# Moving one chunk in eight of the score weighting from GpSimd's add and VectorE's mask to VectorE's add and two ScalarE passes

## The chip, the cores and the metric

The kernel runs on one core of one Trainium2 chip. The metric is device time in microseconds (us) of one execution, the median of several runs. All arithmetic of the part that is changed is in fp32.

## The reference, cut to what matters

The model is a small vision tower of two layers. The change touches the product-key memory of the first layer (`_L0_ffn_ref`). For each of 769 tokens and each of 8 heads, two lists of 64 key scores are formed, the 16 best of each are taken, their 256 pairwise sums are formed and the 16 best of those are kept:

```
scores, idx = top_k(sim, 16)
index = idx0[..., :, None] + idx1[..., None, :] * 64
score = scores[0][..., :, None] + scores[1][..., None, :]
final_scores, pk_idx = top_k(score, 16)
final_scores = softmax(final_scores)
k = einsum('bnhk,bnhkd->bnhd', final_scores, keys_table[ind])
v = einsum('bnhk,bnhkd->bnhd', final_scores, values_table[ind])
```

The weighted sums k and v then feed an attention over 193 tokens of each of 4 images.

## The kernel before

The kernel gathers nothing. For each head it forms the weight of all 64 x 64 = 4096 sums for all tokens, with zero for those that are not among the 16 best, and multiplies this matrix with the key and value tables on TensorE. A head has 32 chunks of 128 sums (keys on the partitions, 770 token columns), so 8 heads have 256 chunks; `h` and `c` are the head and the chunk in the code. A per-token cut was subtracted from the first score list, so a sum is 0 or more exactly where it belongs to the 16 best.

One chunk goes through these steps:

- `spread` (SP): a DMA spreads two rows of the second score list over the partitions into `sp_sb`, a ring of 8 slots (`NS`).
- `add` (GpSimd, L540): `sp_sb` plus the first score list `s0r`, which ScalarE copied out of PSUM (`first_out`, L668). The result goes into `d_sb`, a ring of 4 slots (`ND`) inside the tensor `rings`.
- `exps` (ScalarE, L747): the exponential of the sum less 32, in two halves of 384 and 386 columns, into PSUM banks 0 and 1 (tensor `ps`), one bank for each half.
- `weigh` (VectorE, L1049), the mask pass: (sum >= 0) times the exponential, half by half, into `w_sb`, a ring of 4 slots (`NW`) in `rings`.
- `gather` (TensorE, L1382): the table chunk times `w_sb`, summed over the head's 32 chunks in banks 4 and 5.

The order is that of the code; every engine has one queue, and semaphores tie them. An exponential's half waits for the mask pass of the same half of the chunk before, because the two use the same PSUM bank. A mask half waits for its exponential. Between the chunks each engine does other work at fixed chunk numbers: VectorE picks the 16 best for the next heads (`prepare`, L937 to L1021) and does part of the attention of the head before (`attend`; `normed_kv` at chunk 0, L1058 to L1063), ScalarE does the softmax exponentials after chunks 8 and 24 (L722, L724) and copies (L714 on), TensorE does the attention's products and the transposes of the next scores (`turn_first`, chunks 24 and 25).

Of the kernel before, what the change touches and what calls it, by code (L numbers as in the profile page):

```python
# [19 lines left out]
ALU = mybir.AluOpType  # L20
ACT = mybir.ActivationFunctionType
# [20 lines left out]
H = 8  # L42
# [12 lines left out]
SPLIT = ((0, 384), (384, WIDE))  # L55
# [3 lines left out]
CH = 16  # L59
# [2 lines left out]
NTG = 2 * CH // GRP  # L62
ND, NW, NS = 4, 4, 8
PITCH = 1024

TOK_X, TOK_Z, TOK_H, TOK_U = range(4)
PK_ORDER = 1, 2, 3, 0
# [39 lines left out]
lnf_mean lnf_xc lnf_sq lnf_var lnf_std lnf_rinv x2_spread  # L107
pk_m pk_mc xz_ready unit_done unit_out first_done next_done cut_es z_done z_out z_stored z_in s0_done s0_out
s1_stored settled even_ready
sp0 sp1 sp2 sp3 sp4 sp5 sp6 sp7 dp_ready e_ready w_ready w_used acc0_done acc_read  # L110
tab0 tab1 tab2 tab3 tab4 tab5 tab6 tab7
timed_ready q_done q_ready qk_done sc_ready nm_ready p_exp pt_done pt_ready
vw_done vw_ready pv_done res_att rec_ready rq_turned res_out rq_zero
# [12 lines left out]
def tower(nc, xT, tokp, p64, p128, const, sel, pkw, table, wqo, fir, moe, moe_w, out):  # L126
    with ExitStack() as ctx:
# [142 lines left out]
        def settle(eng):  # L270

            eng.sem_inc(s.settled, 1)

        def nth(h, c):

            return h * 2 * CH + c + 1

        moew = part(s0t[:], [128, 5, E_ * D])
        xpad = part(s0t[:], [128, NB, FAR + T])
# [14 lines left out]
        pe = act = dve = None  # L294
# [74 lines left out]
        @block.sync  # L369
        def _(sp):  # L370
            for dst, src, done in (
                (x_sb[:], xT, s.in_x), (p64_sb[:], p64, s.in_p64), (tokp_sb[:], tokp, s.in_tokp), (pkw_sb[:], pkw, s.in_keys),
                (wqo_sb[:], wqo, s.in_wqo), (moe_sb[:], moe, s.in_moe), (fir_sb[:], fir, s.in_fir),
            ):
                sp.dma_start(dst, src).then_inc(done, 16)

            for g in range(NTG):
                sp.dma_start(tab_sb[:, g].rearrange("p c k -> p (c k)"), table[g].rearrange("(j i) c k -> i j (c k)", j=2)).then_inc(tab_in[g], 16)

            def store_second(p):  # L380

                sp.wait_ge(s.unit_out, SECOND_OUT[p])
                sp.dma_start(s1d[p, :, 0:WIDE], s1f[:, p]).then_inc(s.s1_stored, 16)

            def spread(h, c):

                sp.wait_ge(s.dp_ready, nth(h, c))
                if c == 0 and h % 2 == 0:
                    sp.wait_ge(s.s1_stored, 16 * (h // 2 + 1))
                at = h * NK + 2 * c  # L390
                src = s1d.rearrange("a p n -> (a p) n")[at:at + 2]
                sp.dma_start(sp_sb[:, c % NS], src[:, 0:WIDE].unsqueeze(0).broadcast_to([NK, 2, WIDE])
                             ).then_inc(sp_in[c % NS], 16)

            def store_z(h):

                sp.wait_ge(s.z_out, h + 1)
                if h:
                    sp.wait_ge(s.z_in, 16 * h)
                sp.dma_start(zd[:, 0:CLS].rearrange("a (n t) -> (a n) t", n=NTILE), zt[0:NTILE]).then_inc(s.z_stored, 16)  # L400
                sp.dma_start(zd[:, CLS:FLAT], zt[NTILE:NTILE + 1, h:h + 1]).then_inc(s.z_stored, 16)

            def spread_z(h):
                sp.wait_ge(s.z_stored, 32 * (h + 1))
                if h:
                    sp.wait_ge(s.acc_read, 2 * h + 2)
                sp.dma_start(zb[:, 0:FLAT], zd[:, 0:FLAT].broadcast_to([128, FLAT])).then_inc(s.z_in, 16)

            def next_table(h, g):

                sp.wait_ge(s.w_used, NW + (h - 1) * 2 * CH + (g + 1) * GRP)
                sp.dma_start(tab_sb[:, g].rearrange("p c k -> p (c k)"),
                             table[h * NTG + g].rearrange("(j i) c k -> i j (c k)", j=2)).then_inc(tab_in[g], 16)

            sp.wait_ge(s.even_ready, 1)
            store_second(0)
            for h in range(H):
                for c in range(2 * CH):
                    spread(h, c)
                    g = c // GRP  # L420
                    if c % GRP == 0 and c < CH and h > 0:
                        next_table(h, NTG // 2 + g)
                    if c % GRP == 0 and c >= CH and h < H - 1:
                        next_table(h + 1, g - NTG // 2)
                    if c == Z_STORE_AT:
                        store_z(h)
                    if c == Z_LOAD_AT:
                        spread_z(h)
                    if h == 0 and c == NS:
                        store_second(1)  # L430
                    if h == 1 and c in (0, NS):
                        store_second(2 + c // NS)

            sp.wait_ge(s.w_used, NW + H * 2 * CH)
            sp.dma_start(moew, moe_w).then_inc(s.in_moe_w, 16)
            for a, (lo, hi) in enumerate(HALF_T):
                sp.wait_ge(s.out_ready, a + 1)
                sp.dma_start(out[:, lo:hi], rest[:, lo:hi]).then_inc(s.out_done, 16)
            sp.wait_ge(s.out_done, 32)

        @block.gpsimd
        def _(pool):
# [85 lines left out]

            nc.gpsimd.memset(simc[:], 0.0)
            nc.gpsimd.memset(s1f[:, :, FLAT:WIDE], 0.0).then_inc(s.even_ready, 1)  # L530
            pool.sem_inc(s.dp_ready, NS)
            nc.gpsimd.memset(rq0[:], 0.0)
            nc.gpsimd.memset(rq1[:], 0.0).then_inc(s.rq_zero, 1)

            def add(h, c):
                pool.wait_ge(sp_in[c % NS], 16 * (h * (2 * CH // NS) + c // NS + 1))
                pool.wait_ge(s.w_ready, 2 * (h * 2 * CH + c) + 2)
                if c == 0:
                    pool.wait_ge(s.s0_out, 2 * h + 2)
                tt(d_sb[:, c % ND], sp_sb[:, c % NS], s0r[:, h % 2], ALU.add).then_inc(s.dp_ready, 1)  # L540

            for h in range(H):
                for c in range(2 * CH):
                    add(h, c)

            pool.wait_ge(s.bn_rec, 1)
            prm = moe_sb[:].rearrange("p a (l k) -> p a l k", l=2)
# [18 lines left out]
        def _(act_):  # L566
# [95 lines left out]
            def first_out(h, half):  # L662

                act.wait_ge(s.s0_done, 2 * h + half + 1)
                if half == 0 and h > 1:
                    act.wait_ge(s.dp_ready, NS + (h - 1) * 2 * CH)
                lo, hi = SPLIT[half]
                nc.scalar.copy(s0r[:, h % 2, lo:hi], ps[:, 2 + half, 0:hi - lo]).then_inc(s.s0_out, 1)  # L668

# [71 lines left out]
                        step(h, a)  # L741

            def exps(h, c):
                act.wait_ge(s.dp_ready, NS + nth(h, c))
                for a, (lo, hi) in enumerate(SPLIT):
                    act.wait_ge(s.w_ready, 2 * (h * 2 * CH + c) + a + 2 * ND - 1)
                    nc.scalar.activation(ps[:, a, 0:hi - lo], d_sb[:, c % ND, lo:hi], ACT.Exp,  # L747
                                         bias=eps_sb[:, 2:3]).then_inc(s.e_ready, 1)

            act.wait_ge(s.in_wqo, 16)  # L750
            for h in range(H):
# [58 lines left out]
        def _(dve_):  # L810
# [231 lines left out]
            dve.sem_inc(s.w_used, NW)  # L1042
            dve.sem_inc(s.w_ready, 2 * ND)

            def weigh(h, c):
                dve.wait_ge(s.w_used, h * 2 * CH + c + 1)
                for a, (lo, hi) in enumerate(SPLIT):
                    dve.wait_ge(s.e_ready, 2 * (h * 2 * CH + c) + a + 1)
                    nc.vector.scalar_tensor_tensor(w_sb[:, c % NW, lo:hi], d_sb[:, c % ND, lo:hi], 0.0, ps[:, a, 0:hi - lo],  # L1049
                                                   ALU.is_ge, ALU.mult).then_inc(s.w_ready, 1)  # L1050

# [74 lines left out]
                            first_best(h + 2, k)  # L1126

            dve.wait_ge(s.rq_zero, 1)
            for h in range(H):
                for c in range(2 * CH):  # L1130
                    weigh(h, c)
                    if h > 0:
                        if c == 0:
                            normed_kv(h - 1)
                        attend(h - 1, c)
                    prepare(h, c)
# [60 lines left out]
        def _(pe_):  # L1197
# [127 lines left out]
            def turn_first(h, half):  # L1325

                if half == 0:
                    pe.wait_ge(s.next_done, NEXT_STEPS * h + 13)
                for n in range(3):
                    last = nc.tensor.transpose(ps[:, 2 + half, n * TILE:(n + 1) * TILE],  # L1330
                                               s0p[:, 3 * half + n].rearrange("p k a -> p (k a)"), ident)
                if half:
                    last = mm(ps[:, 3, 384:386], s0p[0:H, NTILE].rearrange("p k a -> p (k a)"),
                              ident[0:H, h:h + 1].broadcast_to([H, 2]), start=True, stop=True)
                last.then_inc(s.s0_done, 1)
# [38 lines left out]
            def gather(h, c):  # L1374
                if c % GRP == 0:
                    pe.wait_ge(tab_in[c // GRP], 16 * (h + 1))
                for a in range(2):
                    pe.wait_ge(s.w_ready, 2 * (ND + h * 2 * CH + c) + a + 1)
                    if c == 0:
                        pe.wait_ge(s.acc_read, 2 * h + a + 1)  # L1380
                    lo, hi = SPLIT[a]
                    last = mm(ps[:, 4 + a, 0:hi - lo], tab_sb[:, c // GRP, c % GRP], w_sb[:, c % NW, lo:hi],  # L1382
                              start=(c == 0), stop=(c == 2 * CH - 1))
                    if c == 2 * CH - 1 and a == 0:
                        last.then_inc(s.acc0_done, 1)
# [244 lines left out]
```

## Time and profile before

| | |
|---|---|
| median of 3 runs | 585.06 us (584.7 to 586.38) |
| profiled execution, its own time | 584.88 us |
| its span in the profile | 583.1 us |
| TensorE matmul busy | 536.4 us, 92% of the span |
| VectorE busy | 437.9 us, 75% |
| ScalarE busy | 379.1 us, 65% |
| GpSimd busy | 446.4 us, 77% |

The loop over the 256 chunks runs from about 66 us of the span to about 490 us; before it stand the token mixing and the first scores, behind it the second layer. In the profile PE is TensorE, PEld its weight loads, DVE VectorE, ACT ScalarE, POOL GpSimd and SP the queue that issues most DMAs. L12 is line 12 of the kernel. The share of an engine's busy time is an average over the span, and matmul durations are modelled, so that a busy PE need not be at its limit. An idle time is put down to what ended last ahead of the waiting instruction.

### The profile page before, as it was taken

How to read it: one execution, taken by the hardware profiler on the slowest of the kernel's cores; microseconds unless marked ns; L12 is line 12 of the kernel's file. 1: busy time of each engine (PE TensorE's matmuls, PEld its weight loads, DVE VectorE, ACT ScalarE, POOL GpSimd, SP SyncE). 2: the span in 40 equal slices, each digit the busy share in tenths (PEclk: the TensorE clock that was granted, in tenths of full speed). 3: DMA queues.
4: the chain of work that ended last, by engine and by line, in shares of the span. 5: the costliest groups of instructions: out<-in, count | busy, mean ns of one | idle time of the engine just before them, and what ended most of it. 6: DMA issues, size and time to landing. Idle time of an engine off the chain costs nothing.

```text
span 583.1 us, 8276 instructions
## 1 busy us (share of the span) xinstructions
PE 536.4 (92%) x2022; PEld 311.7 (53%) x2022; DVE 437.9 (75%) x1532; ACT 379.1 (65%) x867; POOL 446.4 (77%) x349
## 2 busy tenths in 40 slices
PE   4589699999999999999999999999999998877695
PEld 3448355655565555556555655655565556542331
DVE  2457779889989998998999899898867767354412
ACT  3325477878787778788687887878787874410322
POOL 3730699999999999999999999999999996000000
PEclk9995689999999999999999999999999999569578
DMA  7003888999889988998988988889888942000000
GB/s 231 1 2 93 274 273 273 306 314 310 269 274 291 307 282 278 298 302 279 279 302 276 292 290 303 280 268 320 280 278 279 267 150 92 1 1 0 0 0 14
DMA packets 49440, 125.78 MB, mean 216 GB/s; under 512 B 5696, under 2 KB 6416, under 8 KB 49264
## 3 DMA queue, kind: packets, MB, share of 16 engines
q1 hardware_dynamic: 49104, 124.96, 65.8%
q10 hardware_dynamic: 288, 0.30, 0.2%
q8 instruction: 16, 0.26, 0.2%
q14 instruction: 32, 0.26, 0.1%
HBM read 123.43 MB, written 1.80 MB: 215 GB/s over the span
## 4 chain that ended last, share of the span: by engine, by line
PE 77%; DVE 12%; ACT 4%; issue 2%; POOL 2%; DMA 1%; DVEq 0%; ACTq 0%; POOLq 0%
PE ps L1382 52%; DVE rings L1049 4%; PE ps L1498 3%; PE ps L1293 2%; PE ps L1414 1%; PE ps L1411 1%; PE ps L1530 1%; PE ps L1547 1%; DVE zbc L348 1%; ACT ps L747 1%; PE ps L1422 1%; PE ps L1398 1%; PE ps L1443 1%; PE ps L1330 1%; PE ps L310 1%
## 5 line engine op out<-in xcount | busy, mean ns | idle before, releaser
L540 POOL TENSOR_TENSOR rings<-sp_sb,s0t 128x770 f32<-128x770 f32 x256 | 420.5, 1726 | 23.2 <-ACT s0t L668 21.8
L1382 PE MATMUL ps<-rings,tab_sb 128*128 128x384 f32 (+1 forms) x1024 | 362.0, 499 | 3.1 <-issue 2.5
L747 ACT ACTIVATE ps<-rings,eps_sb 128x384 f32<-128x384 f32 (+1 forms) x512 | 278.5, 576 | 84.9 <-DVE rings L1049 78.9
L1049 DVE SCALAR_TENSOR_TENSOR rings<-rings,ps 128x384 f32<-128x384 f32 (+1 forms) x512 | 260.5, 550 | 51.9 <-ACT ps L747 44.6
L1382 PEld LDWEIGHTS ps<-rings,tab_sb 128*128 128x128 f32 x1024 | 184.1, 191 | 138.4 <-DVE rings L1049 34.0
L1498 PE MATMUL ps<-s0t 128*128 128x386 f32 x44 | 18.1, 566 | 3.2 <-ACT s0t L775 3.2
L788 ACT ACTIVATE sp_sb<-ps,bn 128x772 f32<-128x772 f32 x8 | 8.0, 994 | 19.7 <-PE ps L1530 12.4
L1189 DVE TENSOR_TENSOR sp_sb<-sp_sb 128x772 f32<-128x772 f32 x4 | 3.9, 963 | 20.5 <-ACT sp_sb L788 15.2
L941 DVE MATCH_REPLACE8 zbc<-zbc,kv 128x64 f32<-128x64 f32 x96 | 19.2, 208 | 0.0
L937 DVE MAX8 zbc<-kv 128x8 f32<-128x64 f32 x96 | 15.9, 213 | 2.2 <-ACT kv L638 2.0
L722 ACT ACTIVATE a<-a,amax 128x128 f32<-128x128 f32 x32 | 12.4, 387 | 6.8 <-DVE amax L1076 6.8
L1293 PE MATMUL ps<-m_sb,x 64*128 64x256 f32 x48 | 16.3, 482 | 0.0
L348 DVE RECIPROCAL zbc<-zbc 64x386 f32<-64x386 f32 x4 | 10.2, 2558 | 8.0 <-ACT zbc L336 8.0
L945 DVE MAX8 zbc<-zbc 128x8 f32<-128x64 f32 x98 | 16.1, 215 | 0.0
L1498 PEld LDWEIGHTS ps<-s0t 128*128 128x128 f32 x44 | 9.3, 220 | 11.9 <-issue 8.1
L724 ACT ACTIVATE a<-a,amax 65x193 f32<-65x193 f32 x32 | 14.1, 441 | 0.0
L1293 PEld LDWEIGHTS ps<-m_sb,x 64*128 64x128 f32 x48 | 10.4, 233 | 6.2 <-issue 3.9
L333 ACT ACTIVATE zbc<-zbc 64x386 f32<-64x386 f32 x4 | 2.1, 526 | 17.5 <-DVE zbc L342 17.5
L1411 PEld LDWEIGHTS ps<-kvh,q_sb 64*128 64x128 f32 x64 | 8.3, 186 | 9.1 <-issue 9.1
L1414 PE MATMUL ps<-kvh,q_sb 64*65 64x193 f32 x64 | 13.0, 323 | 0.0
L1422 PEld LDWEIGHTS ps<-wqo_sb,kvh 64*128 64x128 f32 x64 | 8.3, 186 | 8.9 <-issue 7.7
L817 DVE BATCH_NORM_STATS2 kv<-ps 128x6 f32<-128x64 f32 (+1 forms) x8 | 1.7, 257 | 14.6 <-PE ps L1211 8.5
(276 smaller groups left out, 573.9 us busy)
## 6 DMA issues: line engine op xcount, KB each, us to landing
sp_sb<-s1d SPq DMA_DIRECT2D x256, 385.0 KB, 4.5
tab_sb<-in_table SPq DMA_DIRECT2D x64, 256.0 KB, 4.9
zbc<-zd SPq DMA_DIRECT2D x8, 384.5 KB, 5.9
s1d<-s0t SPq DMA_DIRECT2D x4, 385.0 KB, 4.5
s0t<-in_moe_w SPq DMA_DIRECT2D x1, 1280.0 KB, 5.3
zbc<-in_pkw SPq DMA_DIRECT2D x1, 256.0 KB, 4.2
wqo_sb<-in_wqo SPq DMA_DIRECT2D x1, 256.0 KB, 4.4
const_sb<-in_const ACTq DMA_DIRECT2D x1, 224.5 KB, 4.3
```

The lines of the kernel that those rows point to most:

```text
L348: link(nc.vector.reciprocal(lnw[:, 2, a:b], lnw[:, 2, a:b]))
L540: tt(d_sb[:, c % ND], sp_sb[:, c % NS], s0r[:, h % 2], ALU.add).then_inc(s.dp_ready, 1)
L747: nc.scalar.activation(ps[:, a, 0:hi - lo], d_sb[:, c % ND, lo:hi], ACT.Exp, bias=eps_sb[:, 2:3]).then_inc(s.e_ready, 1)
L937: last = nc.vector.max(top[:, f, n, 0:8], lists[f])
L941: last = nc.vector.match_replace(rest_sims[:, n, f], top[:, f, n, 0:8], lists[f], NEG)
L945: last = nc.vector.max(top[:, f, n, 8:16], rest_sims[:, n, f])
L1049: nc.vector.scalar_tensor_tensor(w_sb[:, c % NW, lo:hi], d_sb[:, c % ND, lo:hi], 0.0, ps[:, a, 0:hi - lo], ALU.is_ge, ALU.mult).then_inc(s ...
L1293: last = mm(ps[:, bank, 256 * n:256 * n + 256].rearrange("p (k c) -> p k c", k=2), x2[:, lo:lo + TILE], m_sb[:].rearrange("d (k c) -> d k ...
L1382: last = mm(ps[:, 4 + a, 0:hi - lo], tab_sb[:, c // GRP, c % GRP], w_sb[:, c % NW, lo:hi], start=(c == 0), stop=(c == 2 * CH - 1))
L1411: mm(ps[:, q, b * TILE:(b + 1) * TILE], q_sb[:, h % 2, 2 * a + b, 0:TILE], kvh[0:D, 2 * a + b, 0:TILE], start=True, stop=True)
L1414: last = mm(ps[0:n1, q + 1, b * T:(b + 1) * T], q_sb[:, h % 2, 2 * a + b, TILE:T], kvh[0:D, 2 * a + b], start=True, stop=True)
L1498: last = mm(ps[:, a, 0:2 * T], firw[:, k].rearrange("p s d -> p (s d)"), xpad[:, 2 * a:2 * a + 2, FAR - 2 * k:FAR - 2 * k + T], start=(k = ...
```

## The change

Of every eight chunks the second (chunks 1, 9, 17 and 25 of a head) goes another way; the others stay as they are. For such a chunk:

- the add is done by VectorE in two halves, of `sp_sb` and of the first score list still in PSUM banks 2 and 3, two chunks ahead in VectorE's order (ahead of the mask pass of chunk 7, 15, 23 or 31); GpSimd leaves it out;
- ScalarE passes the sum through a parametric ReLU with slope 1e30 for negative values, from `d_sb` into PSUM banks 0 and 1, and then takes the exponential from there straight into `w_sb`: a negative sum becomes a huge negative number and its exponential zero;
- VectorE has no mask pass.

New semaphores `dv_ready`, `steep_done` and `wa_ready` count these steps, and the waits on `w_ready` and `dp_ready` count only the other chunks. TensorE's first transpose of a next head's scores also waits until VectorE has done all the adds that read the banks.

```diff
+VEC_EVERY, VEC_AT = 8, 1
+VCH = 2 * CH // VEC_EVERY
+STEEP = 1e30
+PCH = 2 * CH - VCH
...
+        def on_vector(c):
+            return c % VEC_EVERY == VEC_AT
...
+            before = len([x for x in range(c + 1) if on_vector(x)])
+            return h * VCH + before if on_vector(c) else h * PCH + c + 1 - before
...
+        def d_free(eng, h, c):
+
+            g = h * 2 * CH + c - ND
+            if g < 0:
+                eng.wait_ge(s.w_ready, 2 * ND)
+            elif on_vector(c - ND if c >= ND else c - ND + 2 * CH):
+                eng.wait_ge(s.steep_done, 2 * nth(*chunk_of(g)))
+            else:
+                eng.wait_ge(s.w_ready, 2 * ND + 2 * nth(*chunk_of(g)))
...
+        def w_of(eng, h, c, a):
+
+            if on_vector(c):
+                eng.wait_ge(s.wa_ready, 2 * nth(h, c) - 1 + a)
+            else:
+                eng.wait_ge(s.w_ready, 2 * ND + 2 * nth(h, c) - 1 + a)
...
-                sp.wait_ge(s.dp_ready, nth(h, c))
+                sp.wait_ge(s.dv_ready if on_vector(c) else s.dp_ready, nth(h, c))
...
-                    add(h, c)
+                    if not on_vector(c):
+                        add(h, c)
...
+                g = h * 2 * CH + c
+                if on_vector(c):
+                    act.wait_ge(s.w_used, g + 1)
                 for a, (lo, hi) in enumerate(SPLIT):
-                    act.wait_ge(s.w_ready, 2 * (h * 2 * CH + c) + a + 2 * ND - 1)
-                    nc.scalar.activation(ps[:, a, 0:hi - lo], d_sb[:, c % ND, lo:hi], ACT.Exp,
-                                         bias=eps_sb[:, 2:3]).then_inc(s.e_ready, 1)
+                    if g == 0:
+                        act.wait_ge(s.w_ready, 2 * ND)
+                    else:
+                        w_of(act, *chunk_of(g - 1), a)
+                    if on_vector(c):
+                        nc.scalar.activation(ps[:, a, 0:hi - lo], d_sb[:, c % ND, lo:hi], ACT.Prelu, alpha=STEEP).then_inc(s.steep_done, 1)
+                    else:
+                        nc.scalar.activation(ps[:, a, 0:hi - lo], d_sb[:, c % ND, lo:hi], ACT.Exp,
+                                             bias=eps_sb[:, 2:3]).then_inc(s.e_ready, 1)
+                if on_vector(c):
+                    for a, (lo, hi) in enumerate(SPLIT):
+                        act.wait_ge(s.steep_done, 2 * nth(h, c) - 1 + a)
+                        nc.scalar.activation(w_sb[:, c % NW, lo:hi], ps[:, a, 0:hi - lo], ACT.Exp,
+                                             bias=eps_sb[:, 2:3]).then_inc(s.wa_ready, 1)
...
+            def add(h, c):
+                d_free(dve, h, c)
+                dve.wait_ge(s.s0_out, 2 * h + 2)
+                dve.wait_ge(sp_in[c % NS], 16 * (h * (2 * CH // NS) + c // NS + 1))
+                for a, (lo, hi) in enumerate(SPLIT):
+                    last = nc.vector.tensor_tensor(d_sb[:, c % ND, lo:hi], sp_sb[:, c % NS, lo:hi], ps[:, 2 + a, 0:hi - lo], ALU.add)
+                last.then_inc(s.dv_ready, 1)
...
+            add(0, VEC_AT)
             for h in range(H):
                 for c in range(2 * CH):
-                    weigh(h, c)
+                    if on_vector(c + 2) and c + 2 < 2 * CH:
+                        add(h, c + 2)
+                    elif c + 2 == 2 * CH + VEC_AT and h < H - 1:
+                        add(h + 1, VEC_AT)
+                    if not on_vector(c):
+                        weigh(h, c)
...
+                    if h:
+                        pe.wait_ge(s.dv_ready, NS // VEC_EVERY + h * VCH)
```

VectorE, head 1, from the picking ahead of the mask pair of chunk 23 on, before. `rings` holds both rings, `zbc` and `kv` the lists of the best scores, so rows with them are the picking for later heads:

```order
L941 MATCH_REPLACE zbc<-zbc,kv 128x64 x2
L1049 SCALAR_TENSOR_TENSOR rings<-rings,ps 128x384
L1049 SCALAR_TENSOR_TENSOR rings<-rings,ps 128x386
L1021 RECIPROCAL zbc<-zbc 128x6
L941 MATCH_REPLACE zbc<-zbc,kv 128x64 x2
L1049 SCALAR_TENSOR_TENSOR rings<-rings,ps 128x384
L1049 SCALAR_TENSOR_TENSOR rings<-rings,ps 128x386
L945 MAX zbc<-zbc 128x8 x2
L1049 SCALAR_TENSOR_TENSOR rings<-rings,ps 128x384
L1049 SCALAR_TENSOR_TENSOR rings<-rings,ps 128x386
L945 MAX zbc<-zbc 128x8 x2
L1049 SCALAR_TENSOR_TENSOR rings<-rings,ps 128x384
```

The same place now, with L1101 for the mask pass, L1094 for the add, L1061 on for the picking:

```order
L985 MATCH_REPLACE zbc<-zbc,kv 128x64 x2
L1094 TENSOR_TENSOR rings<-sp_sb,ps 128x384
L1094 TENSOR_TENSOR rings<-sp_sb,ps 128x386
L1101 SCALAR_TENSOR_TENSOR rings<-rings,ps 128x384
L1101 SCALAR_TENSOR_TENSOR rings<-rings,ps 128x386
L1065 RECIPROCAL zbc<-zbc 128x6
L985 MATCH_REPLACE zbc<-zbc,kv 128x64 x2
L1101 SCALAR_TENSOR_TENSOR rings<-rings,ps 128x384
L1101 SCALAR_TENSOR_TENSOR rings<-rings,ps 128x386
L989 MAX zbc<-zbc 128x8 x4
L1101 SCALAR_TENSOR_TENSOR rings<-rings,ps 128x384
L1101 SCALAR_TENSOR_TENSOR rings<-rings,ps 128x386
```

The add of chunk 25 stands ahead of the mask pair of chunk 23; behind the mask pair of chunk 24 the next pair is that of chunk 26.

ScalarE, head 1, from the end of the softmax exponentials behind chunk 24 to chunk 26, before. `a` holds attention scores, `amax` and `asum` their maxima and sums:

```order
L722 ACTIVATE a,asum<-a,amax 128x128
L724 ACTIVATE a,asum<-a,amax 65x193
L747 ACTIVATE ps<-rings,eps_sb 128x384
L747 ACTIVATE ps<-rings,eps_sb 128x386
L747 ACTIVATE ps<-rings,eps_sb 128x384
L747 ACTIVATE ps<-rings,eps_sb 128x386
```

The same place now, with L784 for the slope pass, L791 for the exponential behind it and L786 for the other exponentials:

```order
L752 ACTIVATE a,asum<-a,amax 128x128
L754 ACTIVATE a,asum<-a,amax 65x193
L784 ACTIVATE ps<-rings 128x384
L784 ACTIVATE ps<-rings 128x386
L791 ACTIVATE rings<-ps,eps_sb 128x384
L791 ACTIVATE rings<-ps,eps_sb 128x386
L786 ACTIVATE ps<-rings,eps_sb 128x384
L786 ACTIVATE ps<-rings,eps_sb 128x386
```

Chunk 25 has four passes where it had two, and only the second pair of them names the bias tile `eps_sb`.

## Rows read from the trace of the kernel before

**Rows 1.** Page, costliest groups: line, engine, operation, count, busy us, mean ns, idle before

```profile
L540 POOL TENSOR_TENSOR rings<-sp_sb,s0t 128x770 f32<-128x770 f32 x256 | 420.5, 1726 | 23.2 <-ACT s0t L668 21.8
```

**Rows 2.** Busy us of each engine (instructions) in two stretches, granted clock, DMA

```profile
core 0: us, PE busy (x) PEld busy (x) DVE busy (x) ACT busy (x) POOL busy (x), PEclk, DMA share, GB/s
208.00:260.50 52.50, 52.50 (x206) 30.45 (x204) 47.63 (x173) 41.67 (x98) 52.50 (x34) 1.00 0.90 291
260.50:313.00 52.50, 52.27 (x211) 30.93 (x212) 48.55 (x182) 41.30 (x96) 52.50 (x32) 1.00 0.87 287
```

**Rows 3.** Who waited for whom, whole span: us in total, times, longest

```profile
ACT ps L747 <- DVE rings L1049: 78.9, 158, 2.6
DVE rings L1049 <- ACT ps L747: 44.6, 78, 3.7
...
ACT ps L747 <- POOL rings L540: 5.8, 12, 1.1
...
DVE rings L1049 <- PE ps L1382: 4.1, 8, 1.5
```

**Rows 4.** Timeline, head 4, chunks 6 to 10: start, us, instructions, idle before

```profile
289.95 1.01 DVE L1049 SCALAR_TENSOR_TENSOR rings<-rings,ps 128x384 f32<-128x384 f32 x2
...
290.88 0.43 DVE L989 MAX8 zbc<-zbc 128x8 f32<-128x50 f32 x3
291.27 1.02 DVE L1049 SCALAR_TENSOR_TENSOR rings<-rings,ps 128x384 f32<-128x384 f32 x2
...
291.92 1.09 ACT L747 ACTIVATE ps<-rings,eps_sb 128x384 f32<-128x384 f32 x2 [0.25 <-DVE rings L1049]
...
293.29 1.01 DVE L1049 SCALAR_TENSOR_TENSOR rings<-rings,ps 128x384 f32<-128x384 f32 x2
...
294.60 1.07 ACT L747 ACTIVATE ps<-rings,eps_sb 128x384 f32<-128x384 f32 x2
...
295.91 1.09 ACT L747 ACTIVATE ps<-rings,eps_sb 128x384 f32<-128x384 f32 x2 [0.24 <-DVE rings L1049]
```

**Rows 5.** Timeline, ScalarE, head 4, chunks 17 and 18

```profile
305.90 1.09 ACT L747 ACTIVATE ps<-rings,eps_sb 128x384 f32<-128x384 f32 x2 [0.60 <-DVE rings L1049]
...
308.11 1.09 ACT L747 ACTIVATE ps<-rings,eps_sb 128x384 f32<-128x384 f32 x2 [1.12 <-DVE rings L1049]
```

**Rows 6.** Timeline, ScalarE, head 4, chunks 24 to 26

```profile
317.57 1.09 ACT L747 ACTIVATE ps<-rings,eps_sb 128x384 f32<-128x384 f32 x2 [0.39 <-DVE rings L1049]
...
320.24 1.07 ACT L747 ACTIVATE ps<-rings,eps_sb 128x384 f32<-128x384 f32 x2
...
321.56 1.09 ACT L747 ACTIVATE ps<-rings,eps_sb 128x384 f32<-128x384 f32 x2 [0.24 <-DVE rings L1049]
```

**Rows 7.** Timeline, chunks 30 and 31 of head 4, chunks 1 and 2 of head 5

```profile
328.28 1.02 DVE L1049 SCALAR_TENSOR_TENSOR rings<-rings,ps 128x384 f32<-128x384 f32 x2 [0.63 <-ACT ps L747]
...
329.62 1.02 DVE L1049 SCALAR_TENSOR_TENSOR rings<-rings,ps 128x384 f32<-128x384 f32 x2 [0.32 <-PE ps L1382]
...
331.96 1.09 ACT L747 ACTIVATE ps<-rings,eps_sb 128x384 f32<-128x384 f32 x2 [0.32 <-DVE rings L1049]
...
334.34 1.09 ACT L747 ACTIVATE ps<-rings,eps_sb 128x384 f32<-128x384 f32 x2 [1.29 <-DVE rings L1049]
```

**Rows 8.** Single lines, whole span: ns min/median/max, first and last start, forms

```profile
L747 ACT ACTIVATE ps<-rings,eps_sb x512: 560/576/597, 65.5 to 486.7; 128x384 f32<-128x384 f32 x86, 128x386 f32<-128x386 f32 x85
L708 ACT ACTIVATE q_sb<-ps x16: 467/488/492, 125.3 to 466.6; 64x386 f32<-64x386 f32 x16
L333 ACT ACTIVATE zbc<-zbc x4: 524/526/527, 507.5 to 539.7; 64x386 f32<-64x386 f32 x4
L1058 DVE TENSOR_TENSOR kvh<-ps,zbc x8: 542/558/559, 122.5 to 489.5; 128x384 f32<-128x384 f32 x8
```

**Rows 9.** Chain that ended last, in order of time: start, us, matmuls

```profile
66.84 2.90 PE ps L1382 x4
...
117.89 5.18 PE ps L1382 x16
```

More of the change, by code:

```diff
@@ L109 @@
 s1_stored settled even_ready
-sp0 sp1 sp2 sp3 sp4 sp5 sp6 sp7 dp_ready e_ready w_ready w_used acc0_done acc_read
+sp0 sp1 sp2 sp3 sp4 sp5 sp6 sp7 dp_ready dv_ready steep_done wa_ready e_ready w_ready w_used acc0_done acc_read
 tab0 tab1 tab2 tab3 tab4 tab5 tab6 tab7
@@ L272, in settle, with chunk_of @@
             eng.sem_inc(s.settled, 1)
+        def on_vector(c):
+            return c % VEC_EVERY == VEC_AT
         def nth(h, c):
-            return h * 2 * CH + c + 1
+            before = len([x for x in range(c + 1) if on_vector(x)])
+            return h * VCH + before if on_vector(c) else h * PCH + c + 1 - before
+        def chunk_of(g):
+            return g // (2 * CH), g % (2 * CH)
+        def d_free(eng, h, c):
[11 more added lines that the diff above has]
+                eng.wait_ge(s.w_ready, 2 * ND + 2 * nth(h, c) - 1 + a)
         moew = part(s0t[:], [128, 5, E_ * D])
@@ L530, in _ @@
             nc.gpsimd.memset(s1f[:, :, FLAT:WIDE], 0.0).then_inc(s.even_ready, 1)
-            pool.sem_inc(s.dp_ready, NS)
+            pool.sem_inc(s.dp_ready, NS - NS // VEC_EVERY)
+            pool.sem_inc(s.dv_ready, NS // VEC_EVERY)
             nc.gpsimd.memset(rq0[:], 0.0)
@@ L536, in add @@
                 pool.wait_ge(sp_in[c % NS], 16 * (h * (2 * CH // NS) + c // NS + 1))
-                pool.wait_ge(s.w_ready, 2 * (h * 2 * CH + c) + 2)
+                d_free(pool, h, c)
                 if c == 0:
@@ L665, in first_out @@
                 if half == 0 and h > 1:
-                    act.wait_ge(s.dp_ready, NS + (h - 1) * 2 * CH)
+                    act.wait_ge(s.dp_ready, NS - NS // VEC_EVERY + (h - 1) * PCH)
                 lo, hi = SPLIT[half]
@@ L743, in exps @@
             def exps(h, c):
-                act.wait_ge(s.dp_ready, NS + nth(h, c))
+                act.wait_ge(s.dv_ready if on_vector(c) else s.dp_ready, (NS // VEC_EVERY if on_vector(c) else NS - NS // VEC_EVERY) + nth(h, c))
+                g = h * 2 * CH + c
+                if on_vector(c):
+                    act.wait_ge(s.w_used, g + 1)
                 for a, (lo, hi) in enumerate(SPLIT):
-                    act.wait_ge(s.w_ready, 2 * (h * 2 * CH + c) + a + 2 * ND - 1)
-                    nc.scalar.activation(ps[:, a, 0:hi - lo], d_sb[:, c % ND, lo:hi], ACT.Exp,
-                                         bias=eps_sb[:, 2:3]).then_inc(s.e_ready, 1)
+                    if g == 0:
[12 more added lines that the diff above has]
+                                             bias=eps_sb[:, 2:3]).then_inc(s.wa_ready, 1)
             act.wait_ge(s.in_wqo, 16)
@@ L1047, in weigh @@
                 for a, (lo, hi) in enumerate(SPLIT):
-                    dve.wait_ge(s.e_ready, 2 * (h * 2 * CH + c) + a + 1)
+                    dve.wait_ge(s.e_ready, 2 * nth(h, c) - 1 + a)
                     nc.vector.scalar_tensor_tensor(w_sb[:, c % NW, lo:hi], d_sb[:, c % ND, lo:hi], 0.0, ps[:, a, 0:hi - lo],
@@ L1377, in gather @@
                 for a in range(2):
-                    pe.wait_ge(s.w_ready, 2 * (ND + h * 2 * CH + c) + a + 1)
+                    w_of(pe, h, c, a)
                     if c == 0:
```

## The prediction

> **What bounds the kernel now.** I read the page first, for the engine that is never idle. That looks like GpSimd: its add of the two score parts (L540) takes 420.5 us for 256 chunks, which is 1.64 us a chunk and 32 x 1.64 = 52.6 us a head, and of its 23.2 us of idle time 21.8 lie ahead of the first add [rows 1]. Then I read busy time over two heads, cut at 52.5 us, to see which engines have room: GpSimd 52.50 of 52.50, VectorE 47.63 and 48.55, ScalarE 41.67 and 41.30 [rows 2]. By that alone GpSimd sets the pace and 32 adds less would be a gain. The third view, who waits for whom, says otherwise. If GpSimd set the pace, ScalarE would wait for its sums; in the whole run it does so for 5.8 us. It waits for VectorE for 78.9 us, VectorE waits for ScalarE for 44.6, and VectorE waits for TensorE for 4.1 [rows 3]. So there is a second loop with nearly the same time a head, and it hardly ever meets GpSimd: the exponential of a chunk's half needs the PSUM bank that the mask pass of the chunk before frees, and the mask pass needs that exponential. The two engines take turns, and what either does besides falls between the turns.
>
> The last view is the timeline of that loop around one chunk of each kind. In head 4, chunk 9's exponentials start at 294.60 and chunk 10's at 295.91, so a chunk without extra work costs 1.31 us. The chunk before took 294.60 - 291.92 = 2.68, since four softmax exponentials of the attention stand between. On VectorE the mask pair of chunk 6 starts at 289.95 and the next instruction at 290.88, so a pair holds the queue for 0.93 us; chunk 7's pair starts at 291.27, as soon as the small pieces are through, and chunk 8's at 293.29 [rows 4].
>
> **The change, part by part.**
> *GpSimd loses 32 of 256 adds*: 4 x 1.64 = 6.6 us a head. What waits for them now is at most the 5.8 us of the whole run [rows 3], most of it while the loop starts, where TensorE holds the next steps. I count nothing.
>
> *VectorE gains 32 adds and loses 32 mask pairs.* One half of an add is a 128x384 sum of an SBUF and a PSUM operand; the nearest row takes 0.558 us (L1058) [rows 8], a mask half 1.01 - 0.93 / 2 = 0.545 [rows 4]. So both pairs hold the queue nearly alike: 0.93 from below, 0.93 + 2 x 0.013 = 0.96 from above, I take 0.94. In busy time this cancels. In place it does not: the add of chunk 9 is put ahead of the mask pair of chunk 7, and the mask pair that goes is that of chunk 9.
>
> *ScalarE gains 64 passes.* On a handed-over chunk it runs slope, slope, exponential, exponential. An exponential takes 576 ns, two of them 1.09 us, so one follows another after 1.09 - 0.576 = 0.514, an overlap of 0.062. The trace has no slope pass. Nearest from above is the exponential itself (576); from below the 386-column scaling L708 (488); between them the SBUF-sourced L333 (526), the nearest, since a slope pass also reads SBUF and has no bias tile in the order [rows 8]. I take 526 - 62 = 0.464. Four passes are 2 x 0.464 + 2 x 0.514 = 1.96 us until the next chunk's exponential may start. The bounds are 2 x 0.426 + 2 x 0.514 = 1.88 and, if nothing overlaps, 4 x 0.576 = 2.30.
>
> The Trainium skill (ScalarE: Activation LUTs, What ACT_TABLE_LOAD costs) says that each per-partition pointer operand adds about 93 ns to a pass. The rows show 50 and 88 between lines with and without a bias tile. By the rule alone four passes would be about 1.87 us and the sum below some 3 us smaller, an estimate. The Trainium skill (ScalarE: Activation LUTs, Step-by-step: what each stage is for) has ScalarE faster into PSUM than into SBUF, which speaks against the second exponential, since it writes SBUF; L708 writes SBUF in 488 ns, so the rows show no such price, and by the rule the sum would only grow.
>
> Now the path, chunk kind by chunk kind, in head 4:
> - Chunk 9. The add stands ahead of the mask pair at 291.27, where VectorE has no gap, so that pair and the one at 293.29 move by 0.94. Chunk 8's exponentials (291.92) move with the former, the softmax pieces behind them too, and chunk 9's passes start at 294.60 + 0.94. Chunk 10's exponentials follow 1.96 later where it was 1.31: +0.65. Together +1.59 [rows 4]. VectorE meanwhile stands idle; it has no mask pair to do and its next one waits.
> - Chunk 17. Again +0.94 at 305.90, but there the next exponentials came 308.11 - 305.90 = 2.21 later, because VectorE was long; 1.96 fits inside that, so 0.25 of the shift comes back: +0.69 [rows 5].
> - Chunk 25. As chunk 9: +0.94 at 317.57 and 320.24, then 1.96 in place of 321.56 - 320.24 = 1.32: +1.58 [rows 6].
> - Chunk 1 of the next head. The add goes ahead of chunk 31's mask pair at 329.62. The pair before it starts at 328.28 and holds the queue to 329.21, so 0.41 of the add falls into a gap: +0.53. Chunk 1's passes at 331.96 + 0.53, and 1.96 in place of 334.34 - 331.96 = 2.38, where the scaled head sums held VectorE: +0.11 [rows 7].
>
> A head gains 1.59 + 0.69 + 1.58 + 0.11 = 3.97 us. The same four places recur in every head; chunk 1 of head 0 is added before the loop and costs nothing. 8 x 3.86 + 7 x 0.11 = 31.7. Nothing in the loop has slack to give back, since the two engines follow each other; a few waits for TensorE's attention steps shrink as it catches up, which I put at 1 us. The profiled execution took 584.88 (span 583.1), 0.2 under the median of the runs, 585.06. 584.88 + 31 = 616 us. TensorE needs 5.18 / 4 = 1.30 us of gather a chunk [rows 9] and is not late.
>
> New waits: GpSimd waits for the slope pass before it reuses that ring slot, and stands behind it with room of some 6 us a head; SP's transfer into chunk 17's slot waits for VectorE's add of chunk 9, eight chunks ahead of need. TensorE's first turn of the next head's scores waits for the last add, two chunks earlier on VectorE. None is late next.
>
> **The rivals.**
> - Faster: GpSimd's rate was the bound after all, and the loop only looked tight because it was fed at that rate. Then a head falls to VectorE's busy time, 48.1 us by the two windows [rows 2], and 8 x (52.5 - 48.1) = 35 us go: 550. For it: GpSimd's 52.50 of 52.50. Against: 5.8 us of waiting for it.
> - No change: the extra passes and the add fall into idle time. For it: ScalarE is idle for 11 us of each window, VectorE for 4 to 5 [rows 2]. Against: this idle time is each waiting for the other. It gives 585.
> - Slower by less: the adds hide, the passes do not: chunks 9 and 25 cost 0.65 each, 8 x 1.30 = 10, so 595; if half the adds hide, 605.
> - Slower by more: VectorE's stalls let TensorE rest, and the granted clock falls to its lower level. With the loop just started four gather matmuls took 2.90 us, later sixteen took 5.18 [rows 9]. One head at 2.90 x 32 = 93 us would add about 36: 652. Against: the granted clock is 1.00 in both windows [rows 2], and 1.30 us of gather in a chunk of some 1.78 leaves no long rest.
>
> **How the numbers follow.** My forecast, 616, with its own range 608 to 631 (four passes at 2.30 add 0.34 x 32 = 11, some 0.1 us for the added semaphore waits of each such chunk 3 more; a smaller share of the adds on the path takes 8): 0.76. Slower by less 0.09, of which a third lies within the range; slower by more 0.03. No change 0.05, faster 0.07. The range 603 to 632 leaves out the faster case, no change, the lower part of the hidden adds and the clock case: 2 in 10. A measurement of this kernel tells a change from none from about 0.3%, 1.8 us. Slower by more than that: 0.76 + 0.09 + 0.03 = 0.88; within it 0.05; faster 0.07.
>
> **What would show it.** The period from chunk 9's first pass to chunk 10's exponential near 1.96 us; VectorE idle for ScalarE ahead of the mask pairs of chunks 2, 10, 18 and 26; GpSimd with idle time of some 10 us a head, waiting for VectorE; heads of 56 to 57 us. A head under 52.5 us, or GpSimd still without idle time, would prove it wrong.

## The result, and the profile after

The changed kernel takes 606.66 us, median of 4 runs (605.79 to 607.81), beside 584.88 us (582.23 to 586.38, four runs too) for the kernel before. The ratio is 1.0374 with a 95% interval of 1.0345 to 1.0402: slower by 3.7%. The profiled execution took 606.88 us, with a span of 605.1.

The page of the changed kernel, busy time by engine and then the chain that ended last by engine:

```profile
PE 545.3 (90%) x2022; PEld 309.9 (51%) x2022; DVE 434.1 (72%) x1532; ACT 400.7 (66%) x931; POOL 397.5 (66%) x317
...
PE 43%; DVE 27%; ACT 21%; issue 5%; POOL 2%; DMA 1%; DVEq 0%; ACTq 0%; POOLq 0%
```

The same two lines of the page of the kernel before:

```profile
PE 536.4 (92%) x2022; PEld 311.7 (53%) x2022; DVE 437.9 (75%) x1532; ACT 379.1 (65%) x867; POOL 446.4 (77%) x349
...
PE 77%; DVE 12%; ACT 4%; issue 2%; POOL 2%; DMA 1%; DVEq 0%; ACTq 0%; POOLq 0%
```

GpSimd lost 49 us of work and VectorE about 4, and the span grew by 22. In the chain, VectorE and ScalarE together go from 16% to 48%.

Costliest groups of the changed kernel (L569 GpSimd's add, L786 exponentials, L1101 mask pass, L784 slope pass, L1094 VectorE's add, L791 exponential behind a slope pass):

```profile
L569 POOL TENSOR_TENSOR rings<-sp_sb,s0t 128x770 f32<-128x770 f32 x224 | 371.7, 1683 | 93.5 <-DVE rings L1101 70.3
...
L786 ACT ACTIVATE ps<-rings,eps_sb 128x384 f32<-128x384 f32 x448 | 243.8, 577 | 77.9 <-DVE rings L1101 70.6
L1101 DVE SCALAR_TENSOR_TENSOR rings<-rings,ps 128x384 f32<-128x384 f32 x448 | 227.7, 549 | 79.0 <-ACT ps L786 74.5
...
L784 ACT ACTIVATE ps<-rings 128x384 f32<-128x384 f32 x64 | 28.7, 480 | 9.3 <-DVE rings L1101 5.9
L1094 DVE TENSOR_TENSOR rings<-sp_sb,ps 128x384 f32<-128x384 f32 x64 | 32.2, 543 | 1.8 <-ACT s0t L698 1.8
L791 ACT ACTIVATE rings<-ps,eps_sb 128x384 f32<-128x384 f32 x64 | 33.1, 566 | 0.1
```

Against [rows 1], GpSimd's idle time ahead of its add rose from 23.2 to 93.5 us, and 70.3 of it ends when VectorE frees a ring slot. VectorE's wait for an exponential rose from 44.6 [rows 3] to 74.5. ScalarE's wait for the mask pass fell only from 78.9 [rows 3] to 70.6 + 5.9 = 76.5, the second ahead of slope passes.

Windows over the loop of the changed kernel and over its head 4 (us, busy us of PE, PEld, DVE, ACT and POOL, granted clock, DMA share, GB/s), as in [rows 2]:

```profile
66.00:512.00 446.00, 430.80 (x1614) 244.33 (x1615) 365.62 (x1296) 353.32 (x819) 370.51 (x227) 0.99 0.82 263
290.94:345.85 54.91, 52.88 (x207) 30.18 (x206) 47.62 (x177) 43.32 (x102) 46.93 (x29) 1.00 0.89 276
```

The loop of the kernel before, in the same view:

```profile
66.00:490.00 424.00, 422.57 (x1616) 246.01 (x1616) 370.94 (x1299) 331.32 (x755) 418.89 (x259) 0.99 0.85 277
```

The granted clock is 0.99 of its 2.4 GHz level in both loops, so it plays no part in what the change cost there. GpSimd now stands idle for 8.0 us in head 4.

Timeline of the changed kernel, head 4, chunks 6 to 10, to be laid beside [rows 4]:

```profile
302.20 1.01 DVE L1101 SCALAR_TENSOR_TENSOR rings<-rings,ps 128x384 f32<-128x384 f32 x2
...
303.47 1.00 DVE L1094 TENSOR_TENSOR rings<-sp_sb,ps 128x384 f32<-128x384 f32 x2
...
304.39 1.01 DVE L1101 SCALAR_TENSOR_TENSOR rings<-rings,ps 128x384 f32<-128x384 f32 x2
...
305.03 1.09 ACT L786 ACTIVATE ps<-rings,eps_sb 128x384 f32<-128x384 f32 x2 [1.11 <-DVE rings L1101]
...
307.71 0.88 ACT L784 ACTIVATE ps<-rings 128x384 f32<-128x384 f32 x2
308.54 1.02 ACT L791 ACTIVATE rings<-ps,eps_sb 128x384 f32<-128x384 f32 x2
...
309.46 1.07 ACT L786 ACTIVATE ps<-rings,eps_sb 128x384 f32<-128x384 f32 x2
...
310.13 1.02 DVE L1101 SCALAR_TENSOR_TENSOR rings<-rings,ps 128x384 f32<-128x384 f32 x2 [1.91 <-ACT ps L786]
```

From the mask pair of chunk 6 to that of chunk 7 it was 291.27 - 289.95 = 1.32; with the add between them it is 304.39 - 302.20 = 2.19, so the add costs 0.87. From chunk 8's to chunk 9's start on ScalarE it is 2.68 as before. Chunk 9 then takes 309.46 - 307.71 = 1.75 where it took 1.31: +0.44. VectorE waits 1.91 us for the exponential of chunk 10.

The same view at the passes of chunk 17, chunk 25 and chunk 1 of head 5:

```profile
320.30 0.91 ACT L784 ACTIVATE ps<-rings 128x384 f32<-128x384 f32 x2 [0.63 <-PE ps L1442]
...
322.07 1.08 ACT L786 ACTIVATE ps<-rings,eps_sb 128x384 f32<-128x384 f32 x2
...
335.13 0.89 ACT L784 ACTIVATE ps<-rings 128x384 f32<-128x384 f32 x2
...
336.89 1.08 ACT L786 ACTIVATE ps<-rings,eps_sb 128x384 f32<-128x384 f32 x2
...
347.57 0.91 ACT L784 ACTIVATE ps<-rings 128x384 f32<-128x384 f32 x2 [0.63 <-DVE rings L1101]
...
349.34 1.09 ACT L786 ACTIVATE ps<-rings,eps_sb 128x384 f32<-128x384 f32 x2
```

The four passes take 1.77, 1.76 and 1.77 us. At chunk 17 that is 0.44 less than the 2.21 of [rows 5], at chunk 1 it is 0.61 less than the 2.38 of [rows 7], at chunk 25 it is 0.44 more than the 1.32 of [rows 6].

### The profile page after: what moved, and what is told of

The parts are those of the page before. It is cut to its first block, busy times and chain, and to the rows that moved or that the text cites. A ratio compares the mean times of both kernels' runs of the same rounds, so it can differ in the third digit from the quotient of the medians.

```text
span 605.1 us, 8285 instructions
## 1 busy us (share of the span) xinstructions
PE 545.3 (90%) x2022; PEld 309.9 (51%) x2022; DVE 434.1 (72%) x1532; ACT 400.7 (66%) x931; POOL 397.5 (66%) x317
## 4 chain that ended last, share of the span: by engine, by line
PE 43%; DVE 27%; ACT 21%; issue 5%; POOL 2%; DMA 1%; DVEq 0%; ACTq 0%; POOLq 0%
PE ps L1442 24%; DVE rings L1101 12%; ACT ps L786 9%; ACT ps L784 3%; DVE rings L1094 3%; PE ps L1558 3%; ACT rings L791 2%; ACT a L754 2%; ACT a L752 2%; DVE zbc L985 2%; PE ps L1607 1%; PE ps L1351 1%; PE ps L1590 1%; DVE zbc L376 1%; DVE a L1124 1%
## 5 line engine op out<-in xcount | busy, mean ns | idle before, releaser
L569 POOL TENSOR_TENSOR rings<-sp_sb,s0t 128x770 f32<-128x770 f32 x224 | 371.7, 1683 | 93.5 <-DVE rings L1101 70.3
L1442 PE MATMUL ps<-rings,tab_sb 128*128 128x384 f32 (+1 forms) x1024 | 370.0, 502 | 15.8 <-DVE rings L1101 8.7
L786 ACT ACTIVATE ps<-rings,eps_sb 128x384 f32<-128x384 f32 x448 | 243.8, 577 | 77.9 <-DVE rings L1101 70.6
L1101 DVE SCALAR_TENSOR_TENSOR rings<-rings,ps 128x384 f32<-128x384 f32 x448 | 227.7, 549 | 79.0 <-ACT ps L786 74.5
L784 ACT ACTIVATE ps<-rings 128x384 f32<-128x384 f32 x64 | 28.7, 480 | 9.3 <-DVE rings L1101 5.9
L1094 DVE TENSOR_TENSOR rings<-sp_sb,ps 128x384 f32<-128x384 f32 x64 | 32.2, 543 | 1.8 <-ACT s0t L698 1.8
L791 ACT ACTIVATE rings<-ps,eps_sb 128x384 f32<-128x384 f32 x64 | 33.1, 566 | 0.1
```

What stands on the lines that cost most here:

```text
L791: nc.scalar.activation(w_sb[:, c % NW, lo:hi], ps[:, a, 0:hi - lo], ACT.Exp, bias=eps_sb[:, 2:3]).then_inc(s.wa_ready, 1)
L1094: last = nc.vector.tensor_tensor(d_sb[:, c % ND, lo:hi], sp_sb[:, c % NS, lo:hi], ps[:, 2 + a, 0:hi - lo], ALU.add)
```

## The experiments

Each ratio is against runs of the kernel before on the same chip in the same session. In most of them the choice of chunks is split in two lists: `ADDED` lists the chunks that VectorE adds, `STEEPED` those that ScalarE passes twice and VectorE does not mask; both lists are 1, 9, 17, 25 in the changed kernel. Period means the time from a chunk's first pass on ScalarE to that of the next chunk.

**The adds alone.**

```diff
+ADDED = (1, 9, 17, 25)
+STEEPED = ()
```

> VectorE does the add of chunks 1, 9, 17 and 25, at the places of the change; the mask pair and the single exponential pair stay. Turn-taking theory: only the adds' share of the loss, 0.86 + 0.85 + 0.94 + 0.53 us a head from the comparison of the two traces, less 0.25 for TensorE's wait at chunk 29, so about 2.9 x 8 = 23 us: 608 us, and GpSimd gets idle time. GpSimd-sets-the-pace theory: a gain, 550 to 575. Uniform-work theory (0.68 us a chunk, half of it the add): 596.

Measured: 603.03 us, ratio 1.0314 (1.028 to 1.0348). Its waits:

```profile
ACT ps L798 <- DVE rings L1125: 92.1, 157, 1.8
POOL rings L581 <- DVE rings L1125: 66.4, 87, 2.2
DVE rings L1125 <- ACT ps L798: 40.7, 71, 3.2
```

The moved adds alone cost 17.7 of the 21.8 us, 5 less than the theory's 23. In the trace the periods of chunks 7, 15 and 23 grow as expected, but what chunk 1's add costs at chunk 31 (0.53) comes back at chunk 1 (0.45 in most heads), whose mask pair and long turn are still there. GpSimd waits for VectorE nearly as much as in the changed kernel, and ScalarE's wait for VectorE is what grew (78.9 [rows 3] to 92.1): VectorE has 0.9 us more to do in four of 32 turns.

**The passes alone.**

```diff
+ADDED = ()
+STEEPED = (1, 9, 17, 25)
```

> GpSimd does all 256 adds as before; chunks 1, 9, 17 and 25 get the slope pass and the second exponential and no mask pair. Turn-taking theory: +0.44 at chunks 9 and 25, -0.44 at 17 and -0.6 at 1, so -0.2 us a head, and GpSimd's 52.6 us a head does not let it go lower: 583 to 586. Uniform-work theory (half of 0.68 us for each of the 32 chunks): 596.

Measured: 588.77 us, ratio 1.0059 (1.0037 to 1.0082): more than the theory's 583 to 586. The four periods change as in the changed kernel (in most heads about +0.44 at 9, +0.44 or +0.54 at 25, -0.44 at 17, -0.61 at 1), which nearly cancels. The period of chunk 6 grew by 0.40 to 0.67 in heads 1 to 7. The row of head 4 there at which VectorE begins to mask the attention's scores:

```profile
287.47 0.42 DVE L1146 TENSOR_TENSOR a<-ps,const_sb 128x256 f32<-128x256 f32 x1 [0.53 <-PE ps L1497]
```

VectorE waits for the attention's key scores, a product of TensorE that was ready in time while chunk 1 was slower; in the whole run it waits for it for 5.5 us, 1.7 before. What the passes give back at chunk 1 is lost at chunk 6. The execution in the trace took 585.61 us, the shortest of ten, but its heads 1 to 7 are 3.0 us longer together than before, close to the 3.4 of the medians.

**Less work for GpSimd.** The adds of chunks 1, 9, 17 and 25 cover 2 columns from head 1 on, so those sums are left out.

```diff
-                tt(d_sb[:, c % ND], sp_sb[:, c % NS], s0r[:, h % 2], ALU.add).then_inc(s.dp_ready, 1)
+                n = 2 if h > 0 and c in SHORT else WIDE
+                tt(d_sb[:, c % ND, 0:n], sp_sb[:, c % NS, 0:n], s0r[:, h % 2, 0:n], ALU.add).then_inc(s.dp_ready, 1)
```

> The kernel before, with GpSimd's add of chunks 1, 9, 17 and 25 cut to 2 columns from head 1 on, so the sums of those chunks are left out; nothing else changes. Turn-taking theory: GpSimd was not what the others waited for, 581 to 585. GpSimd-sets-the-pace theory: 7 heads x 4 x 1.5 us = 42 us less, 543, or down to VectorE's busy time, 553.

Measured: 584.42 us, ratio 0.9983 (0.9961 to 1.0004). Heads 2 to 7 are as long as before within 0.05 us. The wait of GpSimd, and its busy time in the stretch of [rows 2]:

```profile
POOL rings L582 <- DVE rings L1126: 37.3, 47, 2.0
```

```profile
208.00:260.50 52.50, 52.50 (x208) 30.83 (x208) 47.62 (x176) 42.26 (x98) 46.45 (x32) 1.00 0.88 288
```

GpSimd goes from 52.50 of 52.50 to 46.45 and nothing becomes faster. An engine without idle time was not the bound; its adds need about as long a head (52.6 us) as the turns that do bind.

**Two and two.** The change with chunks 1 and 17 only, and with 9 and 25 only.

```diff
+ADDED = (1, 17)
+STEEPED = (1, 17)
```

> The change with chunks 1 and 17 of a head alone handed over, 16 in all. Turn-taking theory: both follow VectorE's long pieces, so the passes give back 0.6 and 0.44 us there against 0.53 and 0.85 for the adds, and 0.25 for TensorE's wait at chunk 29: about +0.1 us a head, 584 to 587. Uniform-work theory: half of the whole loss, 596.

```diff
+ADDED = (9, 25)
+STEEPED = (9, 25)
```

> The change with chunks 9 and 25 of a head alone, 16 in all. Turn-taking theory: 0.86 + 0.44 and 0.94 + 0.44 us a head, less up to 0.25 at chunk 29, so 2.45 to 2.7 x 8 = 20 to 21 us: 605. Uniform-work theory: 596.

Measured: 589.2 us, ratio 1.0059 (1.0038 to 1.0081), and 603.03 us, ratio 1.0289 (1.026 to 1.0318). The two excesses, 3.7 and 17.6 us, sum to 21.3, nearly the whole 21.8. Chunks where VectorE's own pieces made the turn long before (1 and 17) cost a fifth of those in quiet turns. The first of the two missed its 584 to 587: chunk 17's add and passes left +0.43 in most heads, chunk 6 again took 0.24 or 0.25 in heads 2, 4 and 6 (0.67 in head 1), and the 0.25 expected back at chunk 29 came in one head only. The second came out 2 us under its 605.

**Chunks chosen by the theory.** Chunks 1, 6 and 22, whose turns were long on VectorE, with the adds ahead of mask pairs where VectorE was thought to have room.

```diff
+ADDED = (1, 6, 22)
+STEEPED = (1, 6, 22)
+ADD_AT = {1: (30, 31), 6: (3, 3), 22: (19, 19)}
```

> The change with other chunks: 1, 6 and 22 in place of 1, 9, 17 and 25, which follow VectorE's long pieces (head sums, attention masks), with the add of chunk 1 halved ahead of the mask pairs of chunks 30 and 31, that of 6 ahead of 3 and that of 22 ahead of 19. Turn-taking theory: a handed-over chunk costs 1.76 us where it had 2.68 and 2.63 after the attention masks, and the adds fall partly into gaps: -0.5 us in even heads, -1.6 in odd ones, 577 us with 574 to 581. Uniform-work theory: 24 x 0.68 = 16 us more, 601.

Measured: 585.46 us, ratio 0.9989 (0.9967 to 1.0012): no change, a miss for the 577. The passes gained 0.9 at chunk 6, 0.8 at 22 and 0.6 at 1, but the adds cost 0.8 at chunk 3 and 0.65 to 0.9 at chunk 19 in heads 2, 4 and 6 (0.3 in 3 and 5), and the period of chunk 29 grew by 0.6 to 0.85 in heads 1 to 6. ScalarE at chunk 29 of head 4, and its wait in the whole run (1.7 us before):

```profile
327.67 0.37 ACT L773 COPY pt<-ps 128x256 f32<-128x256 f32 x1 [0.99 <-PE ps L1519]
```

```profile
ACT pt L773 <- PE ps L1519: 8.1, 13, 1.0
```

ScalarE waits for TensorE's transposes of the attention weights. The next two move these transposes a chunk earlier, in that variant and in the kernel before:

```diff
-Q_AT, QK_AT, VW_AT, PT_AT, Y_AT = 0, 3, 7, 11, 13
+Q_AT, QK_AT, VW_AT, PT_AT, Y_AT = 0, 3, 7, 10, 13
```

> The kernel with chunks 1, 6 and 22 handed over (e6), and TensorE's transposes of the attention weights one chunk earlier in each half (after chunk 10 and 26 in place of 11 and 27). In e6 what chunk 22 gave, 0.8 us a head, came back as ScalarE's wait for these transposes at chunk 29, and 0.3 at chunk 13 in odd heads. Turn-taking theory with TensorE as the next wall: these waits go, 0.8 to 1.0 us x 8 less than e6: 577 to 580. If TensorE is short of time as a whole, the wait only moves: 585.

> The kernel before with the same move of TensorE's transposes alone, nothing handed over. At chunk 29 ScalarE waits 0.13 to 0.26 us a head for them, so at most 8 x 0.25 = 2 us could go, and GpSimd's 52.6 us a head stands in the way: 583 to 585.

Measured: 582.97 us, ratio 0.9967 (0.9942 to 0.9993), and 584.43 us, ratio 0.9989 (0.997 to 1.0008). The first lies between its two forecasts, 577 to 580 and 585. In it the waits at chunks 13 and 29 went, and chunk 0 grew by 0.7 to 1.2 us from head 2 on; VectorE at the end of head 4:

```profile
328.00 0.28 DVE L1168 SCALAR_TENSOR_TENSOR rq<-ps,arec,rq 128x64 f32<-128x64 f32 x1 [0.82 <-PE ps L1530]
```

It now waits for TensorE's attention output. So the wait moved on, which speaks for TensorE being short as a whole. At 0.3% this is the best kernel measured that computes everything, hardly beyond what a measurement can tell.

**Less work for TensorE**, in the kernel before, in the changed one and in the variant with chunks 1, 6 and 22; the products of four chunks are left out but for 8 columns a half:

```diff
                     lo, hi = SPLIT[a]
+                    if c in (4, 12, 20, 28):
+                        hi = lo + 8
```

> The kernel before with TensorE's work cut: the table products of chunks 4, 12, 20 and 28 of every head run over 8 token columns of each half in place of 384 and 386, so that this part of the weighted sums is left out and TensorE has about 4 x 1.27 = 5.1 us less to do a head; all waits and all other engines' work stay. Theory (ScalarE and VectorE taking turns set the time, TensorE follows them): 582 to 585.5 us, of which at most 2 us come from the short waits for the transposes at chunk 29. Rival (TensorE sets the time; it is busy for 422.6 of 424 us of the loop by the profile, and the chain names it for 77% of the span): heads shorter by several us, 545 to 570 us.

> The changed kernel with the same cut of TensorE's table products. Theory: the turns of the two engines set the time by a wider margin than before, so 602 to 607 us. Rival (part of what the change costs is TensorE running late, since its granted clock and its share of the chain have changed): 590 to 600 us.

> The variant with chunks 1, 6 and 22 handed over, with the same cut of TensorE's table products. Theory (what these passes gain is lost again because TensorE, with its whole work, cannot follow; the waits for its transposes at chunks 13 and 29 go when it has less to do): 573 to 580 us, and no wait of ScalarE for the transposes. Rival (the transposes are late because of where they stand in TensorE's order behind a chunk's weights, not because of the work): 583 to 586 us, with these waits still there.

Measured: 582.0 us, ratio 0.9966 (0.9941 to 0.999); 606.64 us, ratio 1.0369 (1.0327 to 1.0412); 575.14 us, ratio 0.9837 (0.9805 to 0.987). An eighth of TensorE's table products is worth 0.3% to the kernel before, nothing to the changed one, and some 9 us to the variant (from 0.9989 to 0.9837 of the kernel before). In the variant the wait for the transposes fell back:

```profile
ACT pt L773 <- PE ps L1521: 2.4, 8, 0.9
```

So TensorE stands right behind the turns of the two engines: it takes what a faster loop gains, and does not matter for a slower one. Nor did the DMA transfers set the time, though their engines are busy for 0.85 of the loop: the variant moves the same 125.8 MB in a shorter time. In the first of the three another wait rose, from 5.8 us [rows 3]:

```profile
ACT ps L747 <- POOL rings L540: 29.6, 62, 0.7
```

**Less work for both** TensorE and GpSimd, the two cuts together, since there each might have hidden the other; those sums and products are left out:

> The kernel before with both cuts at once: GpSimd's adds of chunks 1, 9, 17 and 25 over 2 columns from head 1 on, and TensorE's products of chunks 4, 12, 20 and 28 over 8 columns of each half, so that those sums and products are left out; VectorE and ScalarE keep all their work. With TensorE's cut alone ScalarE's wait for GpSimd rose from 5.8 to 29.6 us, so GpSimd may have been the next bound there. Theory (the turns of ScalarE and VectorE alone need nearly the whole head): 578 to 583 us, with ScalarE's wait for GpSimd gone again. Rival (GpSimd and TensorE hold the loop back jointly, each hiding behind the other, so that relief of one alone shows nothing and of both shows much): 555 to 572 us.

Measured: 579.08 us, ratio 0.9876 (0.9837 to 0.9914). ScalarE's wait for GpSimd is gone again, and that for VectorE is what it was [rows 3]:

```profile
ACT ps L799 <- DVE rings L1126: 76.9, 159, 1.8
...
ACT ps L799 <- POOL rings L582: 4.0, 11, 0.7
```

With both others relieved by over 5 us a head, the turns of ScalarE and VectorE alone keep the heads 2 to 6 within 0.02 to 0.55 us of their length. They set the time of the kernel before; the other two together hold back 1.2%.

## Why the prediction was right or wrong

The forecast was 616 us and the measurement 606.66: the sign and the mechanism held, the size was two fifths too large (31 predicted, 22 measured). The measurement lies in the wide range, 603 to 632, but 1.3 us under the forecast's own 608 to 631. The wide range reached down to 603 for the case that adds hide; what brought the time there was mostly shorter passes, so that it was covered is partly luck.

- *The bound.* Held: the turns of ScalarE and VectorE, not GpSimd. What the prediction did not weigh is the chain of the kernel before, which named TensorE for 77%, and its 422.57 busy of 424 us in the loop. That reading would have made TensorE the bound; with less work for TensorE the kernel before gained 0.3%, so it was not, but it explains why a loop made faster at some chunks gains so little.
- *VectorE's adds.* 0.94 at chunks 9, 17 and 25 and 0.53 at chunk 1 were predicted; the periods of chunks 7, 15, 23 and 31 grew by 0.86, 0.85, 0.94 and 0.53 in most heads. At chunk 7 the add begins 1.27 us behind the pair before it, where the mask pair began at 1.32, and holds the queue for 304.39 - 303.47 = 0.92; together that is 0.87.
- *ScalarE's passes: the term that was mis-sized.* 1.96 us were taken for four; they take 1.75 to 1.77 in most heads, less than the lower bound of 1.88 too. Two slope passes take 308.54 - 307.71 = 0.83, not 0.93, and the two exponentials from PSUM 309.46 - 308.54 = 0.92, not 1.03. The first came from a nearest row (L333, 526 ns [rows 8]) where the pass takes 480; the second from the overlap of exponentials that run the other way. 0.2 x 32 = 6.4 of the 9 us that were too many.
- *The pointer operand and the destination.* The Trainium skill (ScalarE: Activation LUTs, What ACT_TABLE_LOAD costs) has about 93 ns for a pointer operand. The passes from SBUF into PSUM with and without the bias tile differ by 577 - 480 = 97 ns, so the trace agrees, though the function differs too, and the smaller sum by that rule was the nearer one. The Trainium skill (ScalarE: Activation LUTs, Step-by-step: what each stage is for) has PSUM as the faster destination for ScalarE. No such price shows here: an exponential took 566 ns into SBUF and 577 into PSUM, though the two read from different memories as well.
- *Chunk by chunk.* +1.59, +0.69, +1.58 and +0.11 were predicted. Measured in most heads: chunk 9 1.30 (0.86 + 0.44), chunk 17 0.43 to 0.44, chunk 25 1.38 to 1.48, chunk 1 -0.08 (0.53 - 0.61), and at the start of head 1, where chunk 1 took 3.70 us before, -0.9. Over the run the periods at the four places grow by 23 us, where 31.7 were predicted.
- *TensorE's waits.* 1 us was to come back; the period of chunk 29 shrank by 0.18 to 0.26 in heads 1 to 6, 1.3 in all. Not foreseen: 0.25 lost at chunk 6 in the even heads from head 2 on, the same place that took the gain when the passes were made alone. A wait that the prediction did not list, of a slope pass for the ring slot that TensorE frees, is 3.4 us in all; with less work for TensorE it is 0.3 and the time is the same, so it costs nothing.
- *The signs.* GpSimd idle for 8.0 us in head 4, not 10, waiting for VectorE: held in kind. VectorE idle ahead of chunk 10's mask pair: 1.91 us, held. Heads of 56 to 57 us: they lasted 52.8 to 58.3, on the mean 443.0 / 8 = 55.4, a little less.
- *The rivals.* Faster by GpSimd's relief fell with its short adds (0.9983). No change fell by the result. That the adds hide and the passes do not is the reverse of what the runs show: adds alone 17.7 us, passes alone 3.4. The lower clock fell: 0.99 in both loops.

What stays open is how much TensorE's order, rather than its amount of work, costs a faster loop; the one move of the transposes that was tried only moved the wait.

## What to carry to other kernels

A busy share of 100% need not mean that an engine sets the step: ask who waits for it, and if in doubt cut its work and look whether anything moves. Work moved into a loop of two engines that take turns costs here its whole queue time where the turn is tight and little where the other engine was long, so such work is priced chunk by chunk from the timeline, and a chain of passes from the start-to-start times of the same operand kinds. Where three engines need nearly the same time, a gain of one can be taken by the next: the variant that gained nothing gained some 9 us once TensorE had less to do.

## What the runs showed of the hardware that was not expected

Exponentials of 384 and 386 columns follow one another at 0.46 us from PSUM into SBUF (0.92 for two), against about 0.51 from SBUF into PSUM (1.09 for two less the 577 ns of one), though one takes about as long (566 and 577 ns); whether source or destination makes the difference is open. And the parametric ReLU between exponentials, 64 times, brought no table load; all of the changed kernel:

```profile
L608 ACT ACT_TABLE_LOAD x3 | 3.8, 1283 | 1.7 <-PEq L1681 1.6
L601 ACT ACT_TABLE_LOAD x3 | 3.8, 1283 | 0.1
...
L840 ACT ACT_TABLE_LOAD x1 | 1.3, 1283 | 0.0
```

The kernel before has the same seven.
